# Reordering table splits, count bursts and slot sums in an embedding-bag kernel

## The edit

Five things. The index offsets for the gathers are added on VectorE and no longer on GpSimd. The rule that says after which half each slot is summed is another: before, the sums stood at u = 0, 2, 4, 4, 6, 8, 8, 10, 12, 12, 14, 16, 16, 18, 20, 20, 22 and the end; after, at u = 1, 2, 4, 5, 7, 8, 10, 11, 13, 14, 16, 17, 19, 20, 22 and three at the end. In a second half, VectorE and ScalarE take the one-hots before piece 2 and no longer after it, and piece 3 is split there too (it was the first thing of the next half). At the start, piece 1 is split after the one-hots of half (0, 1), and pieces 2 and 3 follow. In every half TensorE does the first burst of counts after the high and middle parts of piece 0; it stood after all parts of pieces 0 and 1.

```diff
--- before.py
+++ after.py
@@ -71,6 +71,7 @@
 
 
 
+    EARLY = 4
     assert 2 * D == P and BT == 4 and C == 2 and (T - TD) % 2 == 0 and NH in (2 * TD - 1, 2 * TD) and TD % 2 == 0 and NP * PC == CH and PC % 2 == 0
     assert J < 32 and F * J <= 60 and BS * CH <= 512 and BH <= 512 and B >= BH and 5 * 2 * YP <= 512
     assert (TD - 1) * V + CH * P <= T * V and V * T < 2 ** 24 
@@ -96,9 +97,8 @@
     assert len(GATHERED) == NG
 
 
-
     def slot_sums_in(u):
-        return [g for g in range(NG) if min(2 * max(0, -(-(33 * g - 5) // 50)), NH) == u]
+        return [g for g in range(NG) if min(-(-(3 * g + 1) // 2), NH) == u]
 
     with ExitStack() as ctx:
         def sb(name, shape, dt):
@@ -310,10 +310,6 @@
             pool.wait_ge(zeroed, 2)
             nc.gpsimd.affine_select(out=identity[:], in_=identity[:], compare_op=ALU.not_equal, fill=1.0,
                                     base=0, pattern=[[-1, P]], channel_multiplier=1).then_inc(identity_made, 1)
-            pool.wait_ge(gather_idx_landed, 16)
-            for t in list(range(TD, T)) + ([TG0] if XB > 0 else []):
-                nc.gpsimd.tensor_scalar(idx_rows[:, t - TG0, :, :], idx_in[:, :, (t - TG0) * J:(t - TG0 + 1) * J],
-                                        float(t * V), None, ALU.add).then_inc(gather_idx_made, 1)
             for g, (t, n) in enumerate(GATHERED):
                 if g in OPENS:
                     pool.wait_ge(gather_idx_made, OPENS[g])
@@ -328,6 +324,12 @@
 
         @block.vector
         def _(dve):
+
+            def gather_indices(t):
+                nc.vector.tensor_scalar(idx_rows[:, t - TG0, :, :],
+                                        idx_in[:, :, (t - TG0) * J:(t - TG0 + 1) * J], float(t * V), None,
+                                        ALU.add).then_inc(gather_idx_made, 1)
+
 
             def spread_indices(i):
 
@@ -350,6 +352,9 @@
 
             dve.wait_ge(idx_landed, 32)
             spread_indices(0)
+            dve.wait_ge(gather_idx_landed, 16)
+            gather_indices(TD)
+
             dve.wait_ge(numbers_made, 2)
             nc.vector.tensor_scalar(part_no[:, 1:2], part_no[:, 0:1], 63, None, ALU.bitwise_and).then_inc(dve_step, 1)
             dve.wait_ge(dve_step, 1)
@@ -457,14 +462,18 @@
             dve.wait_ge(index_q_made, 1)
             dve.wait_ge(number_made, 2)
             first_one_hots()
+            for t in range(TD + 1, T):
+                gather_indices(t)
+            if XB > 0:
+                gather_indices(TG0)
             for s in range(BANKS):
                 keep(0, 0, s)
             split(0, 0)
             for s in range(BANKS, STEPS):
                 keep(0, 0, s)
-            split(0, 1)
             one_hots(0, 1)
-            split(0, 2)
+            for k in range(1, EARLY):
+                split(0, k)
 
             def sum_slot(g):
 
@@ -486,8 +495,6 @@
                         if counting:
                             keep((u + 1) // 2, (u + 1) % 2, s)
 
-                if hb == 0:
-                    split(t, 3)
                 keep_burst(0)
                 if hb == 0:
                     split(t, 4)
@@ -500,8 +507,6 @@
                 elif counting:
                     split(t + 1, 1)
                 keep_burst(2)
-                if hb == 1 and counting:
-                    split(t + 1, 2)
                 if (t, hb) == (0, 1):
                     dve.wait_ge(late_idx_landed, 32)
                 if (t, hb) in ((0, 1), (1, 1)):
@@ -510,6 +515,9 @@
                     find_qh(t)
                 if comparing:
                     one_hots((u + 2) // 2, (u + 2) % 2)
+                if hb == 1 and counting:
+                    split(t + 1, 2)
+                    split(t + 1, 3)
                 for g in slot_sums_in(u):
                     sum_slot(g)
                 keep_sum(t, hb, int(t >= TU))
@@ -645,11 +652,13 @@
                     keep_burst(t + 1, 0, 1)
                     split(t + 1, 1)
                     keep_burst(t + 1, 0, 2)
-                    split(t + 1, 2)
                 if part is not None:
                     spread_low(part)
                 if half_after:
                     weigh(t + 1, 1)
+                if first_next:
+                    split(t + 1, 2)
+                    split(t + 1, 3)
                 keep_sum(t, 1)
 
             first_half(0, True, True)
@@ -765,15 +774,13 @@
                     elif k == NP - 1:
                         last.then_inc(half_summed, 1)
 
-                for k in (0, 1):
-                    sum_hi_mid(k)
-                for k in (0, 1):
-                    sum_lo(k)
+                sum_hi_mid(0)
                 count_burst(0)
-                for k in (2, 3):
+                sum_lo(0)
+                for k in (1, 2, 3):
                     sum_hi_mid(k)
                 count_burst(1)
-                for k in (2, 3):
+                for k in (1, 2, 3):
                     sum_lo(k)
                 if part is not None:
                     turn_indices(part)
```

## The computation

```python
# r_idx: (512, 16, 20) int32; emb: (16, 12500, 64) f32
# W0: (1024, 512), W1: (512, 256), W2: (256, 1)
pooled = jax.vmap(lambda w, i: w[i].mean(axis=1), in_axes=(0, 1), out_axes=1)(emb, idx)
cat = pooled.reshape(B, -1)
h = jax.nn.relu(cat @ W0 + b0)
h = jax.nn.relu(h @ W1 + b1)
out = h @ W2 + b2
return out[:, 0]
```

## Where the time went without the edit

| | us |
|---|---|
| median of 3 runs (542.46 to 542.62) | 542.54 |
| profiled execution | 542.54 |
| its span | 540.7 |
| TensorE matmul busy | 519.4 (96%) |
| VectorE busy | 463.4 (86%) |
| ScalarE busy | 403.7 (75%) |
| GpSimd busy | 391.6 (72%) |
| TensorE busy in 0 to 13.5 / 13.5 to 27 / 27 to 40.5 | 1.70 / 8.77 / 11.99 |
| TensorE busy in 200 to 300 | 100.00 |

### One profiled run, no edit

How to read it: one execution, slowest core, us unless ns; L and a number is a source line. 1 busy time by engine, 2 the same in 40 slices (tenths; PEclk the granted TensorE clock), 3 DMA queues, 4 the chain that set the end, 5 groups by cost and what they waited for, 6 DMA issues and landing times.

```text
span 540.7 us, 16354 instructions
## 1 busy us (share of the span) xinstructions
PE 519.4 (96%) x6614; PEld 397.0 (73%) x6614; DVE 463.4 (86%) x698; ACT 403.7 (75%) x510; POOL 391.6 (72%) x376
## 2 busy tenths in 40 slices
PE   1689999999999999999999999999999999999998
PEld 0467777777777877777787877877778777877442
DVE  6899899999999899999899999899999889975200
ACT  5897797887778878778778778778778778772012
POOL 6777777777777777777777777777777777777200
DMA  7334424424334334334334244234234234358000
GB/s 215 94 92 129 125 61 127 128 59 126 95 92 129 94 93 125 92 93 127 88 96 125 61 115 135 62 99 145 60 96 145 71 92 130 84 136 179 13 0 0
DMA packets 28458, 54.45 MB, mean 101 GB/s; under 512 B 9603, under 2 KB 10883, under 8 KB 28420
## 3 DMA queue, kind: packets, MB, share of 16 engines
q1 hardware_dynamic: 16900, 42.11, 25.5%
q0 software_dynamic: 11520, 11.82, 11.1%
HBM read 53.90 MB, written 0.00 MB: 100 GB/s over the span
## 4 chain that ended last, share of the span: by engine, by line
PE 79%; DVE 14%; issue 4%; ACT 2%; DMA 1%; SPq 0%; DVEq 0%; ACTq 0%
PE ps_sum L750 42%; PE ps_sum L760 22%; PE ps_count L716 8%; PE ps_count L827 5%; DVE rest L391 3%; DVE onehot_h L403 3%; DVE counts L435 2%; DVE lo L397 2%; DVE onehot_q L403 2%; PE ps_sum L855 1%; DVE bag_rows L477 1%; ACT counts L586 1%; ACT onehot_h L607 1%; DMA idx_y<-in_r_idx 1%; PE ps_count L813 0%
## 5 line engine op out<-in xcount | busy, mean ns | idle before, releaser
L324 POOL DMA_INDIRECT rows<-in_L_rec_emb,idx_rows x360 | 388.0, 1078 | 109.7 <-issue 109.2
L750 PE MATMUL ps_sum<-counts,hi_mid 128*128 128x258 fp8e3 x2254 | 285.4, 281 | 3.6 <-ACT counts L586 2.1
L750 PEld LDWEIGHTS ps_sum<-counts,hi_mid 128*128 128x128 bf16 x2254 | 211.2, 97 | 67.3 <-issue 19.5
L586 ACT ACTIVATE counts<-ps_count 128x490 int32<-128x490 f32 (+1 forms) x276 | 159.1, 710 | 24.5 <-PE ps_count L716 24.3
L760 PE MATMUL ps_sum<-counts,lo 128*64 128x258 fp8e3 x2254 | 150.1, 281 | 0.0
L760 PEld LDWEIGHTS ps_sum<-counts,lo 128*64 128x64 bf16 x2254 | 118.5, 108 | 19.9 <-issue 11.0
L568 ACT ACTIVATE onehot_h<-onehot_h,worth 128x4312 bf16<-128x4312 bf16 x22 | 85.6, 3889 | 40.7 <-DVE onehot_h L403 40.7
L397 DVE TENSOR_TENSOR lo<-rest 128x448 bf16<-128x448 f32 x168 | 99.7, 634 | 2.9
L391 DVE TENSOR_TENSOR rest<-values 128x448 f32<-128x448 f32 x168 | 97.0, 617 | 0.7
L578 ACT ACTIVATE hi_mid<-rest 128x896 bf16<-128x896 bf16 x84 | 83.0, 988 | 17.9 <-DVE rest L391 17.9
L435 DVE CAST counts<-ps_count 128x490 int32<-128x490 f32 x138 | 82.8, 646 | 11.0 <-PE ps_count L716 10.9
(11 more groups left out here) (43 smaller groups left out, 61.5 us busy)
## 6 DMA issues: line engine op xcount, KB each, us to landing
values<-in_L_rec_emb SPq DMA_DIRECT2D x84, 448.0 KB, 3.5
rows<-in_L_rec_emb,idx_rows POOLq DMA_INDIRECT x360
counts<-in_L_rec_W SPq DMA_DIRECT2D x2, 768.0 KB, 9.4
idx_y<-in_r_idx SPq DMA_DIRECT2D x2, 300.0 KB, 5.2
w<-in_L_rec_W SPq DMA_DIRECT2D x1, 512.0 KB
counts<-in_L_rec_W SPq DMA_DIRECT2D x1, 512.0 KB, 12.1
idx_in<-in_r_idx SPq DMA_DIRECT2D x1, 200.0 KB, 3.0
idx_y<-in_r_idx SPq DMA_DIRECT2D x2, 60.0 KB, 2.6
```

The lines of the kernel that those rows point to most:

```text
L324: nc.gpsimd.indirect_dma_start(rows[:, g % SLOTS, j, :], None, emb_rows, bass.IndirectOffsetOnAxis(ap=idx_rows[:, t - TG0, n, j:j + 1].bit ...
L586: last = nc.scalar.activation(counts[hb][:, :, 2 * s * BS + g:2 * (s * BS + n) - 1 + g:2], count_bank(s)[g][:, 0:n * CH].rearrange("p (y h ...
L750: nc.tensor.matmul(ps_sum[hb][:, 0:BH], hi_mid[:, k, c, :, :].rearrange("p a d -> p (a d)"), count_bytes[hb][:, k * PC + c, 0:F, :], start ...
```

## On the chip

The kernel now needs 5.2% more time.

The changed kernel takes 571.03 us (median of 4 runs, 569.37 to 572.11) against 542.5 us (median of 4, 542.28 to 542.62): the ratio is 1.0524, with a 95% interval of 1.0498 to 1.055. The profiled execution took 568.82 us, with a span of 567.0 us.

What follows compares the result with a forecast made beforehand. The prediction took TensorE to bound the kernel and added to 542.5 us 15 for slot sums and 7 for first-table index work and a later start, about 565 us; it forecast 564 us, range 552 to 572.

Steps and rivals of the forecast that it cites:

- TensorE sets the pace, so relief on other engines buys nothing: Whole kernel: TensorE bounds it in halves of 20.61 us, so taking work off other engines gains nothing.
- Without a gap from about 40 us: TensorE in the kernel before: works without idle from about 40 us to the end.
- The slack would be 0.2 us: Weighed one-hots before the earlier count burst: 2.50 + 1.16 - 3.43 leaves 0.2 us, nearly none.
- Piece 3's split stays in the chain on either side of keep_sum: Second halves: its 2.4 us is not removed; only the 1.16 us wait before keep_sum can go.
- Each slot sum in an odd half holds TensorE for about 2.2 us: Halves 1, 5, 7, 11, 13, 17, 19: each 2.42 us slot sum holds TensorE about 2.2 us.
- "15 us in all" for the slot sums: Total TensorE delay from slot sums newly placed in seven odd halves: 15 us.
- Index work of the first tables: First tables: spread and find, estimated 1.7 us each, four times, now without slack; about 5 us.
- a later start, 2 us: First half: starts about 2 us later, since piece 1's split waits behind the one-hots.
- GpSimd's work moved to VectorE is off the path: Work moved from GpSimd to VectorE: off the path, with no term in the sum.

## Afterwards

### Why the prediction was right in direction and mechanism, and too small

The main cause of the 28.5 us is a pair of edits that cost little apart. The first count burst of each half moved 3.4 us forward, which used up the slack of what it multiplies, the one-hots that VectorE makes and ScalarE weighs, and the new slot rule put seven slot sums of 2.4 us into the VectorE chain ahead of them. Changed kernel: 571.03 us. With the old slot rule in it: 548.97 us, so 22.1 of the 28.5 us go with that rule. With the old place of the burst in it: 546.56 us. The kernel before with the new slot rule alone: 544.84 us. With the seven sums adding only half of their rows (1.29 us each, not 2.41) the waits fell from about 2.0 to about 0.9 us and the kernel took 556.61 us.

- **TensorE sets the pace, so relief on other engines buys nothing: right.** Undisturbed halves took 20.60 us before and after. "Without a gap from about 40 us" was not quite so: in the kernel before TensorE waited 0.25 us at 116.23 and 0.55 us at 139.70, and three of its halves 2 to 5 took 21.3 to 21.5 us, which does not change the argument.
- **The slack would be 0.2 us, 2.50 plus a vanished wait of 1.16 minus 3.43: right in effect.** In the undisturbed halves 11 and 17 the changed kernel took 20.67 and 20.76 us, against 20.62: the slack was just spent. Taking the one-hots before piece 2, which the change also does, was not tried alone.
- **Piece 3's split stays in the chain on either side of keep_sum: right about the wait, though its place mattered for another reason.** With that split put back, a slot sum still cost a pair of halves 2.1 us, as 43.3 minus twice 20.6, but as two waits of 0.80 and 0.95 us.
- **Each slot sum in an odd half holds TensorE for about 2.2 us: right for six of the seven.** The waits were 2.06, 1.94, 1.92, 2.05, 2.06 and 2.15 us, in halves 7, 9, 13, 15, 19 and 21, and none of 0.5 us or more stood in halves 11 and 17, before which no slot sum lay. The remaining one, the first in time, fell together with index work, in half 3, and made a wait longer that was there without it, by 1.3 us. Late gathers are not the cause: no slot sum of the changed kernel waited for its rows, though GpSimd waited 15.7 us in all for a free slot, against 0.3 before.
- **"15 us in all" for the slot sums: too small; this is the term that was mis-sized.** It measured 22.1 us, the difference between 571.03 and the 548.97 us with the old slot rule. What the sum did not have is TensorE's clock. In four of the eight halves with waits of 1.78 us or more (3, 9, 13 and 19) the granted clock fell from 2.4 to 1.2 GHz behind the wait: halves 9, 13 and 19 took 24.05 to 24.21 us, halves 7, 15 and 21 with waits of the same length 22.76 to 22.87, so a fall costs about 1.3 us. Four falls are some 5.3 of the 7.5 us that TensorE was busy for longer. The runs of the changed kernel had a mean granted clock of 0.982 to 0.988: those at 0.982 took 571.07 and 572.11 us, the profiled one at 0.988 took 568.82. With piece 3's split moved back, which cuts each wait in two, the profiled execution had a clock of 1.00 and took 563.99 us, the others 0.994 to 0.997 and 565.97 to 567.13 us. The sum for the 22.1 us is then: six waits 12.2, half 3's wait longer by 1.3 (3.34 against 2.02 with the old rule), four falls 5.3, and 2.2 between the profiled execution and the median. That is 21.0; the remaining 1 us was not separated, but 0.8 of it is already there at the end of half 2's third burst (84.73 against 83.91 us with the old rule).
- **Index work of the first tables (the calls `spread_indices` and `find_qh`, two each), 5 us, and a later start, 2 us: right within 1 us.** With the old slot rule the kernel took 6.2 us more than before. In that run TensorE waited 0.51 us behind the first spread, 2.02 behind the first find, whose VectorE work took 1.76 us, then 0.55 and 1.77: 4.85 us in all. But the kernel before lost time in those halves too, and against it halves 2 to 5 took only 3.7 us more. The start cost 2.1 us, to the end of half 1's third burst. In half 1 TensorE waited 1.10 us for one-hots that VectorE began behind the late splits of pieces 1 to 3.
- **GpSimd's work moved to VectorE is off the path: not contradicted.** The four index additions after the first one-hots took 0.52 us together. GpSimd waited 10.8 us for its indices, and still no slot sum waited for its rows. That edit was not tried alone.

The Trainium skill, page "TensorE: Matmul & The Clock Gate", section "HAM oscillation — how this bites in real kernels", describes waits between groups of matmuls that let the clock gate close, which lowers the clock, so that the next group starts slowly, over and over. The traces here agree on the effect: in the changed kernel's half 9, behind a wait of 1.94 us, the granted clock was 0.50 from 230 to 232 us, and 14 low-part matmuls took 1.72 instead of 1.02 us. The waits in the kernel which that section of the Trainium skill profiles are of about 3 to 5 us, and every one had this effect. Here waits of 1.92 to 2.06 us had it three times, and as many of 2.05 to 2.15 us did not. For this kernel the measurement decides.

### What to carry to other kernels

Slack is shared. Moving a consumer earlier and putting work into its producer's queue may each fit into the slack of before and together not fit: the sum must be made for both at once, along the producer's whole chain up to the last point where that engine still waited for something. On a TensorE-bound kernel count a wait of about 2 us as more than its length: behind three of six such waits here the clock fell, at about 1.3 us each. The same lost time in two waits of under 1 us came without that price in the profiled execution and with less of it in the others (mean granted clock 0.994 to 0.997 against 0.982 to 0.988).

### What the runs showed of the hardware

Equal waits did not have equal effect. In the changed kernel's profiled execution the clock fell behind waits of 1.92, 1.94 and 2.06 us (halves 13, 9, 19) and stayed up behind 1.78, 2.05, 2.06 and 2.15 us (halves 5, 15, 7, 21). In half 3 it fell behind 3.34 us there and 2.86 us with the shorter sums, but not behind 2.41 us with piece 3's split put back, nor behind 2.02 us with the old slot rule. Behind none of the waits of 0.76 to 1.07 us did it fall in the profiled executions. Of the others only the mean clock is on record: with piece 3's split put back it was 0.994 to 0.997, and these took 2.0 to 3.1 us longer than the profiled one at 1.00. The changed kernel also spread more from run to run, 568.82 to 572.11 us, where the kernel before stayed within 542.28 to 542.97 in all its runs, and its slower runs had the lower mean clock. What decides between equal waits was not found.

At the start the matmuls ran slowly without a fall on record: in the run with the first burst put back, the granted clock reads 1.00 from 20 to 34 us, yet the groups of 14 at 21.88 and 28.47, both behind waits, took 3.17 us each, against 1.82 to 1.84 for such groups later. The changed kernel has the same at its start, where the clock reads 1.00 from 26 to 32 us; its half 3, where it reads 0.50 from 96 to 98 us, shows the same times.

```profile
26.91 1.41 PE L725 MATMUL ps_count<-onehot_h,onehot_q 60*128 60x98 bf16 x30 [1.67 <-ACT onehot_h L576]
28.25 1.72 PE L769 MATMUL ps_sum<-counts,lo 128*64 128x258 fp8e3 x14
...
95.98 1.41 PE L725 MATMUL ps_count<-onehot_h,onehot_q 60*128 60x98 bf16 x30 [3.34 <-ACT onehot_h L576]
97.32 1.72 PE L769 MATMUL ps_sum<-counts,lo 128*64 128x258 fp8e3 x14
```

With equal times behind both waits, the matmuls' own durations are the safer witness at the start of a kernel. That the clock was low there is likely, but not shown.
